# Row-wise user features loaded as 128 rows a block in place of 125 in a graph layer with a mixture-of-experts FFN

### What is the reference?

```python
h = item_feat @ W_item.T + b_item                       # 10000 x 128
b = layernorm(x) @ W_user.T + b_user
x = x + relu(adj @ h + b)                               # adj 10000 x 10000
x_flat = layernorm(x).reshape(-1, 128)
topk_vals, topk_idx = top_k(x_flat @ Wg + bg + bias, 2) # 8 experts
combine = (one_hot(topk_idx, 8) * softmax(topk_vals)[..., None]).sum(axis=1)
h = relu(einsum('td,edh->teh', x_flat, W1) + b1)        # 256 hidden an expert
y = einsum('teh,ehd->ted', h, W2) + b2
x = x + einsum('ted,te->td', y, combine)
```

### What does the change do?

The host lays the row-wise features of each block out as 128 rows of `PARTS[b] * 128` elements, the last three zero, and the load writes all 128 partitions of `x_rows`. All readers still read `x_rows[0:U]` with `U` = 125. The loads of one core move 15 KB more in all.

```diff
@@ load_x, on SP
-                sp.dma_start(x_rows[0:U, 0:PARTS[b], :].rearrange("p q d -> p (q d)"), x[b])\
+                sp.dma_start(x_rows[:, 0:PARTS[b], :].rearrange("p q d -> p (q d)"), x[b])\
                   .then_inc(x_loaded, 16)
@@ kernel, on the host
-            feed[f"x{b}_dram"] = np.ascontiguousarray(
-                x[mine].reshape(PARTS[b], U, D).transpose(1, 0, 2).reshape(U, PARTS[b] * D))
+            rows = np.zeros((P, PARTS[b] * D), f32)
+            rows[0:U] = x[mine].reshape(PARTS[b], U, D).transpose(1, 0, 2).reshape(U, PARTS[b] * D)
+            feed[f"x{b}_dram"] = rows
```

### What did one profiled run look like?

One profiled execution on the slowest core, in us unless ns is written; L12 is line 12 of the kernel. 1 busy time (PEld: TensorE's weight loads), 2 busy tenths in 40 slices (PEclk: granted clock), 3 DMA queues, 4 the chain that ended last, 5 costly groups with the idle time before them and its releaser, 6 DMA issues.

```text
span 264.9 us, 3797 instructions; the slowest of 8 cores (255.1 to 264.9 us)
## 1 busy us (share of the span) xinstructions
PE 233.2 (88%) x1226; PEld 196.6 (74%) x1226; DVE 214.4 (81%) x386; ACT 170.4 (64%) x244; POOL 61.5 (23%) x52
## 2 busy tenths in 40 slices
PE   3679869997539977978999999999999999999995
PEld 2679769987328855757878888888777788786883
DVE  0578977798469869779989899899959977989994
ACT  1346555576357746759668977986559557756761
POOL 0100001021003310360450205221002015953551
PEclk9979979999858997999999999999999999999999
DMA  6999998997997996999999999998999910001001
GB/s 142 287 327 322 204 339 244 270 295 174 291 307 218 242 360 212 260 289 301 285 344 274 291 298 307 317 318 272 283 274 325 319 41 2 1 0 38 3 0 39
DMA packets 20232, 60.37 MB, mean 228 GB/s; under 512 B 2239, under 2 KB 3964, under 8 KB 20214
## 3 DMA queue, kind: packets, MB, share of 16 engines
q1 hardware_dynamic: 20214, 60.14, 74.3%
HBM read 59.49 MB, written 0.64 MB: 227 GB/s over the span
## 4 chain that ended last, share of the span: by engine, by line
PE 56%; DMA 24%; DVE 10%; ACT 4%; issue 3%; SPq 1%; DVEq 0%; ACTq 0%
DMA raw<-adjT_dram 15%; PE acc L428 12%; PE acc L430 12%; PE acc L429 12%; DMA x_rows<-x_dram 5%; DVE adj_lo L745 5%; DMA hid_sb<-itemT_dram 3%; PE hid L428 3%; PE hid L430 3%; PE hid L429 3%; PE hid L441 2%; PE y L428 2%; ACT adj_hi L577 2%; PE y L430 2%; PE y L429 2%
## 5 line engine op out<-in xcount | busy, mean ns | idle before, releaser
L577 ACT ACTIVATE adj_hi<-raw 128x1000 fp32r<-128x1000 f32 (+1 forms) x110 | 108.5, 991 | 48.8 <-DMA raw<-adjT_dram 43.5
L745 DVE TENSOR_TENSOR adj_lo<-raw,adj_hi 128x1000 fp32r<-128x1000 f32 x98 | 119.5, 1234 | 19.2 <-ACT adj_hi L577 15.6
L428 PE MATMUL acc<-adj_hi,h_hi 128*128 128x500 f32 (+1 forms) x234 | 87.7, 375 | 7.9 <-DVE adj_lo L745 3.9
L430 PE MATMUL acc<-adj_hi,h_lo 128*128 128x500 f32 (+1 forms) x234 | 84.6, 361 | 0.0
L429 PE MATMUL acc<-adj_lo,h_hi 128*128 128x500 f32 (+1 forms) x234 | 84.5, 361 | 0.0
L428 PEld LDWEIGHTS acc<-adj_hi,h_hi 128*128 128x128 f32 x234 | 45.9, 196 | 15.4 <-issue 5.6
L430 PEld LDWEIGHTS acc<-adj_hi,h_lo 128*128 128x128 f32 x234 | 45.8, 196 | 6.2
L429 PEld LDWEIGHTS acc<-adj_lo,h_hi 128*128 128x128 f32 x234 | 45.9, 196 | 4.3
L691 POOL TENSOR_TENSOR hid_lo<-hid_sb,hid_hi 128x250 fp32r<-128x250 f32 (+1 forms) x25 | 28.7, 1156 | 75.7 <-ACT hid_hi L577 48.5
L611 ACT ACTIVATE pre<-hid,cst 128x250 f32<-128x250 f32 (+1 forms) x32 | 18.0, 567 | 7.2 <-PE hid L430 4.7
L441 PE MATMUL hid<-x1T,hid_sb 128*128 128x128 f32 x80 | 14.0, 330 | 8.5 <-DMA hid_sb<-itemT_dram 4.5
(11 more groups left out here) (121 smaller groups left out, 303.3 us busy)
## 6 DMA issues: line engine op xcount, KB each, us to landing
raw<-adjT_dram SPq DMA_DIRECT2D x97, 500.0 KB, 6.1
hid_sb<-itemT_dram SPq DMA_DIRECT2D x19, 256.0 KB, 7.8
x1T<-w_dram SPq DMA_DIRECT2D x4, 256.0 KB, 6.9
xT_sb<-w_dram SPq DMA_DIRECT2D x4, 256.0 KB, 7.3
x_rows<-x_dram SPq DMA_DIRECT2D x2, 250.0 KB
xT_sb<-xT_dram SPq DMA_DIRECT2D x2, 250.0 KB, 5.8
raw<-adjT_dram SPq DMA_DIRECT2D x2, 250.0 KB, 4.6
raw<-adjT_dram SPq DMA_DIRECT2D x1, 375.0 KB, 6.6
```

The costliest lines, as they stand in the source:

```text
L428: pe.matmul(out, hi, m_hi, start=start, stop=False)
L430: return pe.matmul(out, lo, m_hi, start=False, stop=stop)
L577: return act.activation(out, in_, ACT.Copy)
L745: last = dve.tensor_tensor(adj_lo[:, c % LO_RING, 0:n], raw[:, c % RING, 0:n], adj_hi[:, c % RING, 0:n], ALU.subtract)
```

### How long did it take before?

| | before |
|---|---|
| device time, median of 3 runs | 265.29 us (265.21 to 266.67) |
| profiled execution | 266.88 us |
| its span on the slowest core (core 3) | 264.9 us (cores 255.1 to 264.9) |
| granted TensorE clock, cores | 0.961 to 0.993 |
| PE, DVE, ACT, POOL busy | 88%, 81%, 64%, 23% |
| DMA queue, share of 16 engines' span | 74.3%, 60.14 MB |
| chain that ended last | PE 56%, DMA 24%, DVE 10%, ACT 4% |

### What happened to the run time?

Slower: a run takes 1.5% more time than it did.

| | before | after |
|---|---|---|
| device time, median of 5 runs each | 266.07 us (265.21 to 266.67) | 269.99 us (268.42 to 272.93) |
| ratio | 1 | 1.0153, 95% interval 1.011 to 1.0196 |
| profiled execution | 266.88 us | 269.23 us |
| its span on the slowest core | 264.9 us (core 3) | 267.2 us (core 6) |
| spans of the cores | 255.1 to 264.9 us, mean 260.8 | 255.4 to 267.2 us, mean 261.9 |

The account below looks back on a forecast made before the run. The prediction took the DMA engines' rate, not arithmetic, to bound the kernel until the tail. Gains of 0.9 us (first load), 0.4 (second) and 1.0 (third) sum to 2.3 us, giving 263.0 us, range 260.6 to 265.4.

Parts of the forecast that it names:

- The step on what sets the pace: Whole kernel until the tail: the rate of the DMA engines streaming the adjacency, not arithmetic, sets the pace.
- The step on the start: First feature load, 125 KB: landing about 1.2 us earlier opens the VectorE chain PE waits for; 0.9 us gained.
- The step on the third load: Third feature load, 250 KB: landing up to 2.3 us earlier, VectorE idle for only 0.7; 1.0 us gained.
- the 0.4 us taken from it: Second feature load, 250 KB, off the chain of waits: the loads behind it gain, 0.4 us.
- The assumption under both: Loads of 125 rows split unevenly over the DMA engines, so everything queued behind waits too; no size of its own.
- The way named to the slower side: Earlier landings shift loads against fixed instruction order, adding a 2.5 us adjacency wait: 266.9 us; slower by over 1% 0.05.

### Why was the prediction wrong?

**What cost the time.** Loading the features as 128 rows in place of 125 made the adjacency loads behind them land later, and TensorE, which had nearly no idle time there, waited for them. The kernel lost 1.5 to 2.0% (1.0153, 1.0202 and 1.0173 in three comparisons, the last two on different chips). That the row count of these loads brings it is shown: with 126 rows in place of 125 the ratio was 1.0121 (1.0062 to 1.0179), and with the host arrays of the change but only the second load in 128 rows it was 1.0001, so the new layout in HBM is not the cause. Why the row count acts on the stream is open. In the kernel before, the three feature loads were its only large loads of 125 rows, called uneven here: such a load lands in 5 parts where one of 128 rows lands in 16. The loss mostly went when the features stayed in 128 rows and something else was made uneven: with the load of the constants cut into 125 and 3 rows, no byte more, the ratio was 1.0049 (1.0004 to 1.0093), and with one spare load of 125 rows, 125 KB more, 1.0069 (1.0028 to 1.011), where the change itself had 1.0173 (1.0104 to 1.0241) on the same chip. That fits the reading that an uneven early load keeps the stream behind it fast. It doesn't prove it, as both of these kernels also have one DMA more than the change; the same edits with even loads, say the constants cut into 64 and 64 rows, weren't run.

**Where it was lost.** In the adjacency stream, not at the loads. From the profiled executions, the start of the instruction of VectorE that ends each block, mean of the 8 cores, in us, and for 140 to 200 us the mean time that one 4,000-byte packet of the DMA engines took, in ns, and how long TensorE was busy, in us (each figure rounded by itself):

```
                                 end of block: 1      2      3 | block 2  block 3 | packet  PE busy
before                                      73.8  155.9  217.6 |    82.0     61.8 |   197     59.4
only first load 128 rows                    75.4  160.0  222.6 |    84.6     62.6 |   201     58.6
only third load 128 rows                    72.9  156.2  219.2 |    83.3     63.0 |   204     58.4
all three, 126 rows                         73.2  155.5  218.0 |    82.3     62.5 |   205     58.7
changed kernel                              72.6  155.7  218.8 |    83.1     63.1 |   206     58.3
changed kernel, second profile              74.3  158.9  222.5 |    84.6     63.6 |   207     57.5
changed kernel, third profile               74.2  159.7  223.7 |    85.6     63.9 |   214     56.9
   same chip, uneven constants              73.8  156.1  218.5 |    82.3     62.4 |   202     58.8
   same chip, spare uneven load             74.0  156.3  218.5 |    82.3     62.2 |   206     58.8
```

The end of block 1 differs little. The three profiles of the change take 1.1 to 3.5 us more than the kernel before for block 2 and 1.3 to 2.1 us more for block 3, in which not one of the three loads lies. The kernel before has one profile only, so in this comparison chips differ too; on the chip of the last three lines the change takes 3.3 us more than with the uneven constants for block 2 and 1.6 us more for block 3. The packets take 206 to 214 ns against 197. Each line is one execution and can be off by a microsecond, so the differences between neighbouring lines say little; the change with the spare load even has the packet time of the change and the block time of the kernel without it.

On the slowest core of the change a part is TensorE's clock. Behind a wait of TensorE of 2 us the granted clock was 0.50 for 6.8 us from 189.6 us on, and 12 matmuls ran in 5 us. Such a fall between 187 and 199 us stands on 5 of the 24 cores in the three profiles of the change, on none of the 8 before, and on 1 and 0 of 8 with the uneven constants and the spare load; but it stands on 2 of 8 with only the third load in 128 rows, which cost nothing that can be measured. The clock is thus a part of the price of a late load and not what made it late.

**The step on what sets the pace held only in part.** The prediction took the rate of the DMA engines, and not arithmetic, to set the pace until the tail. Before the change TensorE was busy for 75.2 of the 82 us from 74 to 156 us, mean of the cores, but for 59.4 of 60 us from 140 to 200 us; and the 121.0 us that SP waited for ring slots on the slowest core are time in which loads waited for VectorE. In the later stretch a stream that lands sooner had little to give, while one that lands later costs at once: TensorE was busy for 58.3 us there after.

**The step on the start failed.** The prediction took 0.9 us from the first load, as one that would land about 1.2 us earlier. Over the 8 cores it took 5.69 us from issue to landing before and 5.65 us after. Read on the slowest core of each, VectorE's first moments start at 7.95 us before and 7.21 us after, but over the 8 cores the mean is 7.90 and 7.86 us: a gain of 0.04 us. The end of block 1 came 1.2 us earlier at the mean, and 0.2 us of it was left at the end of block 2 (155.9 and 155.7 us).

**The step on the third load was half right at the load and wrong behind it.** The prediction took up to 2.3 us off its landing. On the slowest cores it landed in 7.1 us in place of 8.34, over the 8 cores in 7.24 in place of 8.38, and VectorE's 0.7 us of waiting for it went. The prediction took 1.0 us for the end of the kernel from this. With that load alone in 128 rows the ratio was 1.0018 (0.9961 to 1.0074): it gave back nothing. The second load landed in 5.94 us in place of 8.22, but the 0.4 us taken from it didn't come either, with that load alone in 128 rows at 1.0001 (0.9959 to 1.0043).

**The assumption under both failed.** It was that everything queued behind an uneven load waits for it too, so that the loads behind gain when it is split evenly. They landed later. The adjacency loads issued from 140 to 200 us took 5.51 us to their landing before, and 5.67, 5.97 and 6.11 us in the three profiles of the change (means of the cores; 5.67 with the uneven constants on the chip of the last). In the first profile the stream ran at 297.1 GB/s against 300.4 at 140 to 200 us, mean of the cores, with the engines busy for more of the time, 0.958 against 0.931: each packet took longer, 206 ns against 197.

**The way named to the slower side was near, but not it.** It was an adjacency wait of 2.5 us more from earlier landings shifted against the fixed order of the instructions, ending at 266.9 us, and it had a chance of 0.05 for more than 1%. ScalarE's waits for adjacency loads were 40.7 us in all against 43.5, the longest 2.7 against 2.5, so no single wait explains a loss of 3.9 us. A load that met the fixed order did stop TensorE for 2 us on the slowest core, and 6.8 us at half the clock behind it are 3.4 us of TensorE's work at the full one, an estimate; the prediction had no term for the clock. Its origin, earlier landings, has little support: from 20 to 75 us the adjacency loads took 7.05 us in place of 7.22 in the first profile of the change, but 7.43 and 7.38 us in the other two.

The Trainium skill, "DMA: Bandwidth & Descriptors", "Rules for kernel authors", says to use all 16 engines with a partition count that is a multiple of 16. For a load by itself the traces agree for two of the three (8.22 to 5.94 us and 8.38 to 7.24 us at the mean of the cores; the first, 5.69 to 5.65, gained nothing); for this kernel the measurement says the opposite, 1.5 to 2.0% slower.

**What stays open** is how an uneven load helps, and whether it is its shape or one DMA more that took the loss back in the two kernels named above. One idea is that it sets some DMA engines behind the others, that this offset lasts in a stream that is always loading, and that the engines of the 8 cores then ask for memory less in step. It is not shown, and its middle part gets no support: the first and the last of the 16 landings of an adjacency load lay 1.53 us apart at 140 to 200 us before (mean of all cores), 1.46 us in the change, 1.50 us in its last profile and 1.52 us with the uneven constants on the same chip. The DMA share, which was expected to fall, stayed at 0.96 with the spare uneven load although its loss was mostly gone. Other contents of the same idea, such as the effect of only one core being uneven, weren't tried.

### What carries over to other kernels?

Where all cores stream from memory without a pause, the landing time of one small load says little on the end: ask what the change does to the stream behind it, and time it. Before taking the stream for what sets the pace, look how busy TensorE is in that stretch: at 59.4 of 60 us there is little for a faster stream to win. Don't expect parts of such a change to add up: here 0.7%, 0.0% and 0.2% alone made 1.5 to 2.0% together. And compare a quantity over all cores before taking it from the slowest one of each profile, as the slowest is another core each time.

### What did the runs show of the hardware that was not expected?

Between 125 and 126 rows in three small loads lies 1.2% of the kernel (1.0062 to 1.0179), though one row is 1 to 2 KB: a load of 125 rows lands in 5 parts, one of 126 in 14. A stream of 50 MB a core depends on such loads near its start: with 128-row loads only it was 1.7% slower than the kernel before (1.0104 to 1.0241), with the constants in 125 and 3 rows, one DMA more, 0.5% (1.0004 to 1.0093). The packets of the adjacency stream took 197 ns at 140 to 200 us with the loads of 125 rows and 206 to 214 ns without, at a higher DMA share (0.93 and 0.95 to 0.97) and no more throughput (300.4 GB/s, and 297.1 in the first profile of the change).
